# Group normalisation, shift and blur of 32 images: which image and channel sits on which partition

### Which function is being tuned?

```python
def _gn(v, G=32, eps=1e-5):
    g = v.reshape(B_, G, C_ // G, H_, W_)
    m = jnp.mean(g, axis=(2, 3, 4), keepdims=True)
    s = jnp.var(g, axis=(2, 3, 4), keepdims=True)
    return ((g - m) / jnp.sqrt(s + eps)).reshape(v.shape)
...
off_round = jax.lax.stop_gradient(jnp.round(offset))
out = _displace(inp, off_round.astype(jnp.int32))
frac = offset - off_round
...
kern = jnp.exp(-(dx * dx + dy * dy) / (2.0 * SIGMA ** 2))
kern = kern / jnp.sum(kern, axis=(1, 2), keepdims=True)
...
x = x + _L0_conv_ref(_gn(x), L0_conv_offset)
```

### Which lines change?

`image_of_partition` gets another formula. The channel becomes `p // 4 % 8`. The image becomes twice a number from 0 to 7, plus `p // 64`; that number is `p % 4`, plus 4 where p lies in the second 32 of its 64 partitions. No other line differs; the table of rows and the masks are computed from the function.

```diff
 def image_of_partition():
 
     p = np.arange(128)
-    return 2 * (p % CH) + p // 64, p // 8 % CH
+    return 2 * (p // 32 % 2 * 4 + p % 4) + p // 64, p // 4 % CH
```

### Where does the old version spend its time?

One profiled execution on the slowest core, in us unless ns is written; L12 is line 12 of the kernel. 1 busy time (PEld: TensorE's weight loads), 2 busy tenths in 40 slices (PEclk: granted clock), 3 DMA queues, 4 the chain that ended last, 5 costly groups with the idle time before them and its releaser, 6 DMA issues.

```text
span 990.2 us, 3636 instructions
## 1 busy us (share of the span) xinstructions
PE 201.4 (20%) x896; PEld 195.9 (20%) x896; DVE 872.1 (88%) x940; ACT 714.4 (72%) x412; POOL 321.9 (33%) x196
## 2 busy tenths in 40 slices
PE   0322122212122220222221122211222202222110
PEld 0322122212122220122221122211222201222110
DVE  5389899999999998899848959989999899969994
ACT  3998878777786868787878776786868777777700
POOL 3032241444423431333222316226251253322311
DMA  8999999999999999999999999999999999999966
GB/s 359 429 363 394 403 425 422 418 401 425 413 424 408 405 418 427 420 418 428 423 426 427 429 424 396 399 414 407 425 422 418 429 400 417 419 398 429 423 297 277
DMA packets 28233, 403.48 MB, mean 407 GB/s; under 512 B 3506, under 2 KB 3506, under 8 KB 3634
## 3 DMA queue, kind: packets, MB, share of 16 engines
q0 software_dynamic: 27648, 402.67, 98.1%
q1 hardware_dynamic: 562, 0.57, 0.2%
HBM read 201.90 MB, written 201.33 MB: 407 GB/s over the span
## 4 chain that ended last, share of the span: by engine, by line
DMA 77%; POOL 8%; DVE 6%; issue 4%; ACT 3%; POOLq 0%; ACTq 0%; DVEq 0%
DMA out<-tiles,row_of 74%; POOL tiles L184 8%; DMA tiles<-x,row_of 4%; DVE tiles L434 2%; ACT unread L239 2%; DVE rowblur L409 1%; DVE tiles L436 1%; DVE rowblur L414 1%; ACT unread L243 1%; DVE normed L393 1%; DMA row_of<-rows 0%; POOL out L189 0%; POOLq L92 0%; DVE scale L348 0%; DVE shift L351 0%
## 5 line engine op out<-in xcount | busy, mean ns | idle before, releaser
L239 ACT ACTIVATE unread<-tiles 128x4096 uint8<-128x4096 f32 x94 | 340.0, 3617 | 195.3 <-DMA tiles<-x,row_of 195.0
L243 ACT ACTIVATE unread<-tiles,nmean_p 128x4096 uint8<-128x4096 f32 x94 | 348.7, 3710 | 3.0
L184 POOL DMA_INDIRECT tiles<-x,row_of x96 | 157.6, 1641 | 537.6 <-DMA out<-tiles,row_of 532.1
L434 DVE SCALAR_TENSOR_TENSOR tiles<-rowblur,ratio,tiles 128x272 f32<-128x272 f32 (+15 forms) x192 | 300.2, 1564 | 4.6
L213 PE MATMUL mean_ps<-nmean_p,mask 128*128 128x1 f32 x448 | 100.7, 353 | 612.0 <-ACT unread L239 584.3
L213 PEld LDWEIGHTS mean_ps<-nmean_p,mask 128*128 128x128 f32 x448 | 98.0, 330 | 614.6 <-ACT unread L239 587.0
L189 POOL DMA_INDIRECT out<-tiles,row_of x96 | 164.1, 1710 | 119.2 <-DVE tiles L434 94.5
L409 DVE SCALAR_TENSOR_TENSOR rowblur<-normed,ratio 128x272 f32<-128x272 f32 (+9 forms) x96 | 152.2, 1586 | 3.4
L436 DVE TENSOR_TENSOR tiles<-rowblur,tiles 128x272 f32<-128x272 f32 (+9 forms) x96 | 146.6, 1527 | 3.3
L414 DVE SCALAR_TENSOR_TENSOR rowblur<-normed,ratio,rowblur 128x240 f32<-128x240 f32 (+9 forms) x96 | 145.6, 1517 | 3.4
L213 PE MATMUL var_ps<-var_p,mask 128*128 128x1 f32 x448 | 100.7, 353 | 131.5 <-DVE var_p L338 131.5
(11 more groups left out here) (34 smaller groups left out, 25.9 us busy)
## 6 DMA issues: line engine op xcount, KB each, us to landing
tiles<-x,row_of POOLq DMA_INDIRECT x96, 15.0
out<-tiles,row_of POOLq DMA_INDIRECT x96, 17.9
mask<-masks SPq DMA_DIRECT2D x1, 448.0 KB, 3.3
row_of<-rows SPq DMA_DIRECT2D x1, 48.0 KB, 1.9
offs<-offset SPq DMA_DIRECT2D x1, 48.0 KB
plan_sb<-planned SPq DMA_DIRECT2D x1, 0.4 KB
offs_p<-offset SPq DMA_DIRECT2D x1, 0.4 KB
steps_sb<-steps SPq DMA_DIRECT2D x1, 12.0 KB
```

The costliest lines, as they stand in the source:

```text
L184: pool.indirect_dma_start(tiles[:, n % SLOTS, :], None, x_rows, bass.IndirectOffsetOnAxis(ap=row_of[:, n:n + 1], axis=0)).then_inc(loaded[ ...
L239: nc.scalar.activation(unread[:], tiles[:, n % SLOTS, :], ACT.Identity, scale=-1.0 / HW, accum_out=nmean_p[:, i % 2, j:j + 1]).then_inc(nm ...
L243: nc.scalar.activation(unread[:], tiles[:, n % SLOTS, :], ACT.Square, bias=nmean_p[:, i % 2, j:j + 1], accum_out=m2_p[:, i % 2, j:j + 1]). ...
L434: ins = nc.vector.scalar_tensor_tensor(y, t, ratio[:, (tap + 1) // 2, p, 1:2], y, ALU.mult, ALU.add)
```

### How fast was the old version?

| | us |
|---|---|
| median of 3 runs | 996.84 |
| lowest and highest | 996.53, 1000.92 |
| the profiled execution | 992.01 |
| its span, first to last instruction | 990.2 |

### What happened to the run time?

Change in run time: -1.5%.

| | median us | lowest, highest | ratio to before, 95% interval |
|---|---|---|---|
| before, first comparison | 998.88 (4 runs) | 996.53, 1009.87 | |
| after, first comparison | 984.38 (4 runs) | 982.2, 986.91 | 0.9854 [0.9815, 0.9893] |
| before, second comparison | 989.6 (27 runs) | 982.72, 1000.65 | |
| after, second comparison | 984.38 (12 runs) | 980.09, 989.47 | 0.9962 [0.9934, 0.9990] |

The changed kernel is faster, by 1.5% in the first comparison and by 0.4% in the second. Some executions of one program are slower than the rest of its own; the ratios and intervals leave these out, and so are not the quotients of the medians (0.9947 in the second comparison). The two intervals do not overlap.

The account below looks back on a forecast made before the run. The prediction took the DMA transfers to set the pace, with all else following a ring of ten tiles. Every step was put at 0, so 996.84 - 0 = 996.8 us, range 978 to 1015.

Parts of the forecast that it names:

- Steps 1 to 3: GpSimd's issues, the masks with their products, and the sums over channels of a group stay the same; cost 0 each.
- The forecast of no change: Whole kernel keeps its rate and time, 996.8 us, with 992 to 1001 as its own range; chance 0.43.
- rival A: Transfers: rows 48 MiB apart collide and the change cures it; 973.4 us if all, 985.1 if half; chance 0.30.
- the mixed stretch: From 100 to 933.7 us, where loads and stores alternate; 417 GB/s before, forecast to stay at 415 to 419.
- The step that failed: Order of addresses within a transfer: rate taken as unchanged at 417 GB/s, so 0 us.
- The term so put at nothing: Effect of the new address order on transfers: 0 us, bounded by 23.4 us gain and 48.8 us loss.
- My row of 394 for 75 to 100 us: Transfer rate in GB/s before; taken as the worst 25 us with a full queue, bounding the loss at 48.8 us.
- The 2.0 us: Most that 75 to 100 us could gain if it ran at 428 GB/s instead of 394.
- the 23.4 us: Largest gain: 21.4 us from 100 to 933.7 us at the rate of loads alone, plus 2.0 from 75 to 100.
- The rule of the Trainium skill: Rows whose pitch is a large power of two copy at down to half rate; a few KiB of padding restore it.
- Rival B: Transfers: eight neighbouring rows, one 128 KiB stretch, crowd the memory; 1009.1 us at 411 GB/s, 1023.7 at 404; chance 0.22.
- Rival C: Transfers gain but VectorE takes over as the bound, cutting the gain to about 2.3 us: 994.5 us; chance 0.05.

Follow-up runs that it names:

- Copies: Kernels before and after without norm, shift and blur, each tile stored as loaded: 964.15 us with the layout before, 953.35 us with the changed one.
- halves: Changed kernel, but partitions 64 to 127 hold images 8 to 15 instead of the odd ones: 982.03 us, 0.9932 of the kernel before.
- eight images: Kernel before with another layout, two neighbouring channels of each of eight images side by side: 1004.88 us, 1.005 of the kernel before.
- other walk: Kernel before with the same sets of eight rows, ordered channel c and c + 4 of one image, then the next image: 988.66 us, ratio 0.9914.
- pairs: Copies of both layouts, one store and one load issued together and both awaited: 1276.04 us (before) and 1276.26 us (changed).
- Stores alone, one image per set: Copies with one image in each four partitions and the four 32 further on, changed to only 96 stores after ten first loads: 542.84 us.

### Why was the prediction right or wrong?

Steps 1 to 3, that nothing but addresses changes, held: the busy times of VectorE (872.1 and 871.3) and TensorE (201.4 both), and the issue of a load (mean 1641 and 1624 ns, median 1355 and 1336), stayed within 1.5%.

The forecast of no change failed, by little: both intervals leave out 1. The measured 984.38 us lies in the range of 978 to 1015, which was wide enough to hold either sign, and at the place of rival A's half (985.1). In the second comparison alone, at 0.4%, the outcome would have been within the 0.5% that I called no change. The rate over the mixed stretch rose by 3 GB/s (417 to 420), just beyond the 2.5 that I had named as the sign of being wrong, and by 2 in the second profile (419). The step that failed is the reason I gave for taking the rate as it was: that "the 11 GB/s lost later come with the mixing of loads and stores, which the change leaves alone". Both halves are wrong. Copies mix them at 430 GB/s, so most of the loss comes with the computation; and the part that does belong to mixing depends on the layout, from 349 to 431 GB/s between 75 and 100 us. The term so put at nothing measured 14.5 us in the first comparison and 5.2 in the second. That loads alone ran at 428 in the layout before was right and did not bear on it, since the dip was seen only with loads and stores in the queue. My row of 394 for 75 to 100 us was the clue that a layout can matter. The 2.0 us at which I priced it fit the 1.5 us that the trace gained there; the other 5.8 us of the two traces came as 3 GB/s over the mixed stretch. Two of my readings of the rates were off without moving the sum much: 428 is not the best rate anywhere (slices of the page reach 429), and 394 is not the worst of 25 us with a full queue (600 to 625 us ran at 391).

Rival A had the sign, and in the first comparison the size, half of the 23.4 us. That size is luck: its mechanism, rows 48 MiB apart, is refuted by three runs (halves, eight images, other walk), and with the second comparison's 5.2 us the half of 11.7 would have been twice too large. Of its signs, ScalarE's wait for loads did shrink, from 195.0 to 164.7 us, but the mixed stretch stayed under the 422 GB/s that it asked for. The rule of the Trainium skill that I set beside it ("DMA: Bandwidth & Descriptors", section "Latency and other measured facts", row pitch at large powers of two) would have had a gain due; in these runs a distance of 48 MiB side by side, which is no power of two, costs nothing (982.03 us with it, 984.38 without).

Rival B, crowding of neighbouring rows, is refuted: all three layouts with eight neighbouring channels side by side are faster than before. Rival C decides nothing over the run, but shows at its end: after, VectorE alone holds 78 us of the chain near the end, and its share of the whole chain rose from 6% to 30%.

The cause stays open: which property of the addresses makes the difference. Fewer images side by side is better in the order 16, 8, 4, 2, but the other walk over the very sets of before gains as much. And in pairs it is nothing. Nor was it tried which engine's work takes the rate from 430 to 417; GpSimd's longer issues are a lead and no more. And why the kernel before took 998.9 and 997.5 us in two sets of runs and 989.6 and 989.1 in two others is not explained; the last three of these sets were on three different chips, and the chip of the first is not on record.

### What carries over to other kernels?

Where transfers set the pace and their engines are always busy, read GB/s and not busy shares, and read them at the first mixing of loads and stores: a dip there that loads alone do not have is a reason to try other layouts of addresses. Here the gain was 0.4 to 1.5%, for one line of host code. Before a loss of rate is laid to one cause, run the transfers without the computation; it takes one kernel and separates the two. With gains of this size compare in many runs and more than once, since the reference itself moved by 1%, and look how far a profiled execution lies from its median before its trace is made to explain it.

### What did the runs show of the hardware that was not expected?

- Mixed loads and stores of 16 KiB rows settle at 427 to 430 GB/s with no computation beside them, and at 410 to 421 beside it.
- The same rows in another order over the partitions make between 349 and 431 GB/s from 75 to 100 us, and no difference when a single store and load are in flight (13.16 us a pair in both layouts).
- A load's issue takes GpSimd 1641 ns on the mean with the computation running and 972 ns without; why is not shown.
- Stores alone, one image per set, begin at 431 GB/s and go on at 419 (one run).
